# Row sums of four gathered embedding tables: element-wise adds in place of a reduction per batch, clears moved to GpSimd, counting started ahead of the first MLP layer

## What was changed

Batches are now ordered table by table (10 batches of 5 rows of each bag) where they went round the 4 tables. The reduction of each batch (5 rows to 1, then an add to the pooled sum) becomes one element-wise add of the whole batch to an accumulator of the same size: the first batch of a table is only kept in its buffer, the second is added to it, and after the tenth the accumulator is reduced across once. A buffer is free when its add is done; the buffer of a table's first batch together with that of its second. The clear of the raw table buffers leaves DVE for GpSimd, in ten smaller pieces that cover only columns no load fills, and only the loads from the tail pieces on wait for it. The clear of the pooled sums is gone. The gather indices are loaded second. TensorE counts four groups ahead of the first layer of the MLP and two more behind each of its four parts, ScalarE copies in the same order.

```diff
--- before.py
+++ after.py
@@ -50,6 +51,7 @@
     PARTS = [[(0, P)] if PIECE[c + 1] <= LAST else [(0, P - 16), (P - 16, P - 1)] for c in range(NC)]
     WIDE = max(b - a for a, b in zip(PIECE, PIECE[1:])) * E
     RAW, SMALL = 10, 9
+    TAIL = PIECE.index(LAST)
     PACE = [NG + NG // 2, 2 * NG, 2 * NG + NG // 2]
     SPLIT_AT = {(1, 1): 0, (2, 2): 1, (3, 4): 2, (3, 5): 3, (0, 0): 4, (0, 1): 5, (0, 3): 6}
     JOIN_AT = (0, 2)
@@ -60,7 +62,8 @@
     KD, KH, KF = DD // P, HID // P, ALL * E // P
     GJ = 5
     GN = NSLOT * GJ
-    NSUM = G * BAG // GJ
+    NSTEP = BAG // GJ
+    NSUM = G * NSTEP
     NGB = 3
     MAGIC = 1.5 * 2.0 ** 23
     assert BAG % GJ == 0 and BAG <= HALF and ROWS % 2 == 0 and len(PIECE) == NC + 1
@@ -107,7 +110,7 @@
         g_row = sb("gather_row", [P, G * NSLOT * BAG], i32)
         g_rows = sb("gathered_rows", [P, NGB * GN * E], fp32)
         g_buf = [g_rows[:, i * GN * E:(i + 1) * GN * E].rearrange("p (s j e) -> p s j e", s=NSLOT, j=GJ) for i in range(NGB)]
-        g_sum = sb("gathered_sum", [P, NSLOT, E], fp32)
+        g_acc = sb("gathered_added", [P, NSLOT, GJ, E], fp32)
         g_pool = sb("gathered_pooled", [P, G // 2, NSLOT * 2 * E], fp32)
         ramp = sb("ramp", [P, P], bf16)
         ident = sb("ident", [P, P], fp32)
@@ -161,8 +164,8 @@
         g_idx_loaded = sem("gather_index_loaded")
         rows_ready = sem("rows_ready")
         gathered = [sem(f"gathered{i}") for i in range(NGB)]
-        g_summed = sem("gathered_rows_summed")
-        g_added = sem("gather_added")
+        g_added = sem("gathered_rows_added")
+        g_summed = sem("gathered_table_summed")
         spilled = sem("spilled")
         back_loaded = sem("sums_loaded_back")
         layer1_loaded = sem("layer1_loaded")
@@ -180,6 +183,10 @@
         def loads_until(n):
             return sum(16 * len(PARTS[x % NC]) for x in range(n % RAW, n + 1, RAW))
 
+        def adds_until(n):
+            g, step = divmod(n, NSTEP)
+            return g * (NSTEP - 1) + max(step, 1)
+
         def wait_used(engine, n):
             t, c = divmod(n, NC)
             if c < NC - 1:
@@ -206,10 +213,10 @@
                 sp.dma_start(idx[:, :], bag_index[t, :, :]).then_inc(index_loaded, 16)
 
             load_index(0)
+            sp.dma_start(g_row[:, :], gather_index[:, :]).then_inc(g_idx_loaded, 16)
             with nc.allow_non_contiguous_dma(reason="bias columns, once"):
                 for dst, src in ((xT, dense_T), (w_d1, d_w1T)):
                     sp.dma_start(dst, src.rearrange("(k p) n -> p k n", p=P)).then_inc(layer1_loaded, 16)
-                sp.dma_start(g_row[:, :], gather_index[:, :]).then_inc(g_idx_loaded, 16)
                 for dst, src in ((w_d2, d_w2T.rearrange("(k p) n -> p k n", p=P)),
                                  (b_d1[:, :], d_b1.rearrange("(k p) -> p k", p=P)),
                                  (b_d2[:, :], d_b2.rearrange("(p n) -> p n", n=1)),
@@ -217,8 +224,9 @@
                                  (b_o2[:, :], o_b2.rearrange("(p n) -> p n", n=1)),
                                  (w_o2[:, :], o_w2T.rearrange("(k p) n -> p (k n)", p=P))):
                     sp.dma_start(dst, src).then_inc(dense_loaded, 16)
-            sp.wait_ge(tails_zero, 1)
             for c in range(NC):
+                if c == TAIL:
+                    sp.wait_ge(tails_zero, RAW)
                 load_piece(c)
             load_index(1)
             sp.dma_start(w_dense[:, :], o_w1T[0:E, :]).then_inc(weights_loaded, 16)
@@ -233,7 +241,7 @@
                     load_piece((t + 1) * NC + c)
                 if t < T - 2:
                     load_index(t + 2)
-            sp.wait_ge(g_summed, NSUM)
+            sp.wait_ge(g_added, adds_until(NSUM - 1))
             sp.dma_start(w_b, o_w1T[E + KA * P:, :].rearrange("(k p) n -> p k n", p=P)).then_inc(weights_loaded, 16)
             sp.wait_ge(slot_done, (T - 1) * NSLOT)
             sp.dma_start(w_a, o_w1T[E:E + KA * P, :].rearrange("(k p) n -> p k n", p=P)).then_inc(weights_loaded, 16)
@@ -252,11 +260,17 @@
             pool.wait_ge(constants, 2)
             nc.gpsimd.affine_select(out=ident[:, :], in_=ident[:, :], compare_op=ALU.not_equal, fill=1.0,
                                     base=0, pattern=[[-1, P]], channel_multiplier=1).then_inc(constants, 1)
+            pool.wait_ge(constants, 3)
+            for n in range(RAW):
+                c = n % NC
+                w = 0 if c >= TAIL else (PIECE[c + 1] - PIECE[c]) * E
+                nc.gpsimd.memset(raw[n][P - 32:P, w:], 0.0).then_inc(tails_zero, 1)
+                pool.wait_ge(tails_zero, n + 1)
             pool.wait_ge(rows_ready, G)
             for n in range(NSUM):
-                step, g = divmod(n, G)
+                g, step = divmod(n, NSTEP)
                 if n >= NGB:
-                    pool.wait_ge(g_summed, n - NGB + 1)
+                    pool.wait_ge(g_added, adds_until(n - NGB))
                 for x in range(GN):
                     s, j = divmod(x, GJ)
                     c = (g * NSLOT + s) * BAG + step * GJ + j
@@ -310,15 +324,26 @@
                 dve.wait_ge(rest_ready, n + 1)
                 nc.vector.tensor_tensor(last, left, second, ALU.subtract).then_inc(table_split, 1)
 
-            def sum_gathered(n):
-                m, i = divmod(n, 2)
+            def add_gathered(n):
+                g, step = divmod(n, NSTEP)
+                if step == 0:
+                    return
                 dve.wait_ge(gathered[n % NGB], (n // NGB + 1) * (16 * GN))
-                dve.wait_ge(g_added, n + 1)
-                nc.vector.tensor_reduce(g_sum[:, :, :], g_buf[n % NGB][:, :, :, :].rearrange("p s j e -> p s e j"),
-                                        AX.X, ALU.add).then_inc(g_summed, 1)
-                dve.wait_ge(g_summed, n + 1)
-                pooled = g_pool[:, m % (G // 2), :].rearrange("p (s i e) -> p s i e", s=NSLOT, i=2)[:, :, i, :]
-                nc.vector.tensor_tensor(pooled, pooled, g_sum[:, :, :], ALU.add).then_inc(g_added, 1)
+                if step == 1:
+                    dve.wait_ge(gathered[(n - 1) % NGB], ((n - 1) // NGB + 1) * (16 * GN))
+                    if g >= 1:
+                        dve.wait_ge(g_summed, g)
+                    before = g_buf[(n - 1) % NGB]
+                else:
+                    dve.wait_ge(g_added, adds_until(n) - 1)
+                    before = g_acc
+                nc.vector.tensor_tensor(g_acc[:, :, :, :], before[:, :, :, :], g_buf[n % NGB][:, :, :, :], ALU.add
+                                        ).then_inc(g_added, 1)
+                if step == NSTEP - 1:
+                    dve.wait_ge(g_added, adds_until(n))
+                    pooled = g_pool[:, g // 2, :].rearrange("p (s i e) -> p s i e", s=NSLOT, i=2)[:, :, g % 2, :]
+                    nc.vector.tensor_reduce(pooled, g_acc[:, :, :, :].rearrange("p s j e -> p s e j"), AX.X, ALU.add
+                                            ).then_inc(g_summed, 1)
 
             def join_halves(t):
                 i = t % 2
@@ -342,12 +367,10 @@
                         if (k, p) == JOIN_AT and t >= 1:
                             join_halves(t - 1)
                         if (k, p) in SUM_AT and 1 <= t <= NSUM // 2:
-                            sum_gathered(2 * (t - 1) + SUM_AT.index((k, p)))
+                            add_gathered(2 * (t - 1) + SUM_AT.index((k, p)))
                         if not last and (k, p) == INDEX_AT:
                             split_index(t + 1)
 
-            nc.vector.memset(raw_all[P - 32:P, :], 0.0).then_inc(tails_zero, 1)
-            nc.vector.memset(g_pool[:, :, :], 0.0).then_inc(g_added, 1)
             dve.wait_ge(constants, 1)
             split_index(0)
             dve.wait_ge(g_idx_loaded, 16)
@@ -390,17 +413,16 @@
                 nc.scalar.activation(half_sum[i * HALF:(i + 1) * HALF, :], ps_acc[i][(1 - i) * HALF:(2 - i) * HALF, :],
                                      ACT.Copy).then_inc(half_ready, 1)
 
+            for n in range(4):
+                copy_counts(0, n)
             act.wait_ge(dense_loaded, 6 * 16)
             for m in range(KH):
-                if m == KH - 1:
-                    for n in range(2):
-                        copy_counts(0, n)
                 relu(h_d[:, m, :], ps_acc[m % 2][:, :], b_d1[:, m:m + 1], m + 1)
-            for n in range(2, 3 + KH):
+                for n in range(4 + 2 * m, 6 + 2 * m):
+                    copy_counts(0, n)
+            for n in range(4 + 2 * KH, NG):
                 copy_counts(0, n)
             relu(dense_x[:, :], ps_acc[KH % 2][0:E, :], b_d2[:, :], KH + 1)
-            for n in range(3 + KH, NG):
-                copy_counts(0, n)
             for t in range(T):
                 for n in range(NG, GT):
                     copy_counts(t, n)
@@ -459,7 +481,7 @@
             def transpose_gathered(x):
                 if x == 0:
                     pe.wait_ge(constants, 3)
-                    pe.wait_ge(g_added, NSUM + 1)
```

(16 more changed lines are left out.)

## What the kernel has to compute

```python
def _mlp(x, w1, b1, w2, b2):
    h = jax.nn.relu(x @ w1.T + b1)
    return jax.nn.relu(h @ w2.T + b2)
dense_x = _mlp(dense_features, d_w1, d_b1, d_w2, d_b2)           # 512 x 512 -> 512 -> 64
pooled = jax.vmap(lambda tbl, idx: jnp.take(tbl, idx, axis=0).sum(axis=1))(emb_tables, sparse_features)
emb_x = jnp.transpose(pooled, (1, 0, 2)).reshape(B, -1)          # 26 tables of 12500 x 64, batch 512, bags of 50
features = jnp.concatenate([dense_x, emb_x], axis=1)
logits = _mlp(features, o_w1, o_b1, o_w2, o_b2)                  # 1728 -> 512 -> 1
```

## Baseline

| | before |
|---|---|
| time, median of 3 runs | 1349.93 us (1348.29 to 1351.59) |
| time of the profiled execution | 1351.51 us |
| its span | 1349.6 us |
| granted TensorE clock, mean | 0.982 |
| PE busy | 1239.1 us (92%) |
| DVE busy | 1239.8 us (92%) |
| ACT busy | 1066.3 us (79%) |
| POOL busy | 918.0 us (68%) |
| chain that ended last | DVE 46%, PE 43%, issue 9% |
| DVE one-hots (L294), both forms | 468.7 + 380.5 us |
| DVE table splits (L309, L311) | 166.9 + 168.1 us |
| DVE sums of gathered batches (L317), 40 | 96.8 us |
| POOL indirect DMAs (L263), 800 | 917.1 us busy, 276.1 us idle before them |

### Its profile

How to read it: one execution, slowest core, us unless ns; L and a number is a source line. 1 busy time by engine, 2 the same in 40 slices (tenths; PEclk the granted TensorE clock), 3 DMA queues, 4 the chain that set the end, 5 groups by cost and what they waited for, 6 DMA issues and landing times.

```text
span 1349.6 us, 80068 instructions
## 1 busy us (share of the span) xinstructions
PE 1239.1 (92%) x37304; PEld 1068.9 (79%) x37304; DVE 1239.8 (92%) x1716; ACT 1066.3 (79%) x1177; POOL 918.0 (68%) x807
## 2 busy tenths in 40 slices
PE   6899898999999999899898998999989999898998
PEld 2788787888888789788787888888878888787943
DVE  6999998999999999999999999999999999999500
ACT  3789787888888879798897888988879888887801
POOL 4873778777777777777777777777777877730000
PEclk9899999999999999899999999999999999999999
DMA  6232424324243232433324243232432424325020
GB/s 198 64 85 56 107 66 108 89 75 99 53 133 80 72 85 75 105 76 106 85 67 111 69 107 85 75 99 66 120 85 68 93 69 123 86 62 159 6 77 1
DMA packets 60104, 116.11 MB, mean 86 GB/s; under 512 B 19073, under 2 KB 21889, under 8 KB 59776
## 3 DMA queue, kind: packets, MB, share of 16 engines
q1 hardware_dynamic: 34176, 84.73, 21.6%
q0 software_dynamic: 25600, 26.27, 10.6%
HBM read 108.30 MB, written 2.62 MB: 82 GB/s over the span
## 4 chain that ended last, share of the span: by engine, by line
DVE 46%; PE 43%; issue 9%; ACT 1%; DMA 1%; SPq 0%; DVEq 0%
DVE onehots L294 29%; PE ps_pooled L451 27%; PE ps_counts L432 11%; DVE table_rest L309 7%; DVE gathered_sum L317 5%; PE ps_counts L469 4%; DVE table_last_part L311 2%; PE ps_pooled L469 2%; ACT counts L379 1%; DVE lo_twice L279 1%; DVE pooled_stage L329 1%; DMA counts<-d_w1T 1%; DVE gathered_pooled L321 0%; DVE hi_twice L276 0%; DVE quotient L273 0%
## 5 line engine op out<-in xcount | busy, mean ns | idle before, releaser
L379 ACT ACTIVATE counts<-ps_counts 128x980 bf16<-128x980 f32 (+1 forms) x1144 | 1045.5, 984 | 196.1 <-PE ps_counts L432 178.3
L263 POOL DMA_INDIRECT gathered_rows<-tables,gather_row x800 | 917.1, 1146 | 276.1 <-issue 242.9
L451 PE MATMUL ps_pooled<-counts,table_rest 128*64 128x128 bf16 x8624 | 854.2, 223 | 12.6 <-issue 12.4
L451 PE MATMUL ps_pooled<-counts,table_raw 128*64 128x128 bf16 x8624 | 833.3, 223 | 18.7 <-issue 16.1
L451 PE MATMUL ps_pooled<-counts,table_last_part 128*64 128x128 bf16 x8624 | 818.3, 221 | 8.1 <-issue 7.8
L451 PEld LDWEIGHTS ps_pooled<-counts,table_raw 128*64 128x64 bf16 x8624 | 724.0, 111 | 70.1 <-issue 16.9
L451 PEld LDWEIGHTS ps_pooled<-counts,table_rest 128*64 128x64 bf16 x8624 | 744.9, 111 | 14.8 <-issue 14.6
L451 PEld LDWEIGHTS ps_pooled<-counts,table_last_part 128*64 128x64 bf16 x8624 | 740.7, 112 | 13.1 <-issue 12.8
L294 DVE TENSOR_TENSOR onehots<-hi_twice,ramp 128x1280 bf16<-128x1280 bf16 (+1 forms) x616 | 468.7, 761 | 22.7 <-PE ps_counts L432 22.4
L432 PE MATMUL ps_counts<-onehots 50*128 50x98 bf16 x11264 | 374.4, 206 | 55.8 <-DVE onehots L294 27.1
L294 DVE TENSOR_TENSOR onehots<-lo_twice,ramp 128x980 bf16<-128x980 bf16 (+1 forms) x616 | 380.5, 618 | 0.0
(11 more groups left out here) (31 smaller groups left out, 111.9 us busy)
## 6 DMA issues: line engine op xcount, KB each, us to landing
table_raw<-tables SPq DMA_DIRECT2D x88, 448.0 KB
table_raw<-tables SPq DMA_DIRECT2D x44, 416.0 KB
gathered_rows<-tables,gather_row POOLq DMA_INDIRECT x800
table_raw<-tables SPq DMA_DIRECT2D x22, 336.0 KB
index<-bag_index SPq DMA_DIRECT2D x22, 128.0 KB
table_raw<-tables SPq DMA_DIRECT2D x44, 60.0 KB
pooled_spill<-pooled_stage SPq DMA_DIRECT2D x10, 256.0 KB
counts<-pooled_spill SPq DMA_DIRECT2D x1, 2560.0 KB, 10.6
```

Source lines behind the costliest of these rows:

```text
L263: nc.gpsimd.indirect_dma_start(g_buf[n % NGB][:, s, j, :], None, tables.rearrange("t v e -> (t v) e"), bass.IndirectOffsetOnAxis(g_row[:, ...
L379: nc.scalar.activation(out, src, ACT.Copy).then_inc(counts_ready, 1)
L451: last = nc.tensor.matmul(ps_acc[t % 2][h:h + HALF, k * SLOT:(k + 1) * SLOT], part[x][:, w:w + E], cnt[:, l, :], start=(n < 2), stop=(n >= ...
```

## Expected

DVE bounded the kernel before; GpSimd was to bind after: on at 127 us, 37 x 29.0 to near 1200, gathers summed by about 1206.5, then 128 us: about 1335. Predicted 1336 us, 1325 to 1346 (8 in 10).

## Timing with the edit

Change in run time: +1.1%.

The changed kernel took 1366.63 us (median of 5 runs, 1362.34 to 1369.46), the kernel before in the same comparison 1351.03 us: a ratio of 1.0113, 95% interval 1.0085 to 1.0141. It is slower by 1.1%; 1336 us was forecast.

What follows compares the result with a forecast made beforehand.

Steps and rivals of the forecast that it cites:

- GpSimd will bind: Gathers of tables 1 to 20: two batches take 58 us, more than DVE's table; DVE catches up at about table 7.
- 29.0 us per batch, with 0.1 us for the adds: GpSimd's gathers: 37 batches keep 29.0 us each; adds may hold GpSimd up by 0.1 us per batch, 4 us in all.
- The way to slower that the prediction named: Every add holds GpSimd for all its 1.5 us, 1.1 us more per batch, end about 1375 us; slower given 0.07.
- The start gains about 6 us: Start of the kernel: the 8.59 us memset leaves DVE, and its first split moves from 36.51 to about 30 us.
- The later release of the first buffers: First batch's buffer comes free only at the second sum's place of table 1, about 125.4 us; GpSimd goes on at 127.
- What follows the last sum stays 128 us: End of the kernel: what follows the summing of the gathers keeps its 128 us.
- A table of 54.4 us without the gathers: DVE in tables 1 to 20: shorter adds take 2.7 us from most tables, from 57.1 to about 54.4 us.

## Afterwards

### Why the prediction was wrong

**The main cause.** The element-wise adds of 1280 fp32 columns hold GpSimd's indirect DMA issues up, which the reductions in their place did not, and GpSimd's issues had become what sets the end. An issue that began with an add took 2.28 us, one beside a reduction 0.94 us. With the adds a batch of 20 issues took 29.70 us where it had taken 28.99 us, 26 us over the 37 batches behind the first three. With the adds cut to 4 of 64 columns, and all else of the change kept, a batch took 29.11 us and the kernel 1342.54 us, against 1366.63 us. With the reductions put back, which also freed the first buffers 10.1 us earlier, it took 1345.93 us, below the 1351.39 us of before.

**GpSimd will bind: right.** It was argued that two batches of 29.0 us need more than the 57.1 us that a table took, so that a faster DVE runs into the gathers at about table 7 and then waits for every odd batch. DVE first waited for rows in table 9, from there on for every odd batch, and the chain that ended last is 64% GpSimd.

**The step that failed: 29.0 us per batch, with 0.1 us for the adds.** The prediction took GpSimd's pace over from the kernel before, as if it did not depend on what DVE executes, and named 4 us for the adds in all; its forecast, 1336 us against a sum of 1335 us without them, took in hardly any of that. The measured term is 26 us. A row for it lay on the table: an issue of the kernel before that began 0.08 us into a split of 1.09 us (which reads an fp32 tensor and the upper halves of it as bf16, both from SBUF) took 1.82 us against 1.01 us, so that it ended 0.81 us after the split.

```profile
132.82 1.09 DVE L311 TENSOR_TENSOR table_last_part<-table_rest 128x896 bf16<-128x896 f32 x1
```

By that row an issue that begins with an add of 1.5 us takes about 2.3 us (an estimate). The missing row was its counterpart: two issues beside the 2.44 us reduction took 0.94 and 0.95 us. Read together they say that an add can hold an issue for nearly its own length, where the reduction holds none. The way to slower that the prediction named was this mechanism, with every add holding GpSimd in full; it was sized at 1.1 us per batch and 1375 us, and came to 0.7 us and 1366.6 us; 22 of the 36 adds caught an issue near their start. On SBUF, the Trainium skill ("SBUF — State Buffer", section "Who interferes with whom") says that a DVE instruction with two SBUF inputs contends with a GpSimd instruction that reads SBUF, and that `tensor_reduce` on this chip never does. The traces agree: 2.28 us for an issue begun with an add, 0.94 us beside a reduction; the issues' row numbers lie in SBUF.

**The start gains about 6 us: right.** The first split came 5.4 us earlier, and the kernel with the reductions put back was 5.5 us faster than before; that this gain is the start's alone was not tested.

**The later release of the first buffers: right, 2.3 us too small.** After its first three batches GpSimd has to wait for a free buffer. It went on at 122.31 us before, was to go on at 127 us, and went on at 129.31 us. With the first add moved one place forward it went on at 117.45 us and the kernel took 1355.19 us, 11.4 us less, so the move from 122.31 us costs as well; but that kernel is still slower than before, at 29.66 us per batch.

**What follows the last sum stays 128 us: wrong by 5 us.** From the last sum to the end it took 133.1 us. The two windows below are the stretch from TensorE's first count behind the last sum to the first matmul that uses the weights kept in the gather buffers, in the kernel before and in the changed one (columns: the stretch; its length; busy time and instructions of PE, PEld, DVE, ACT and POOL; granted clock; share and rate of the DMA):

```profile
1222.98:1297.40 74.42, 67.84 (x1997) 58.60 (x1998) 45.38 (x66) 48.86 (x54) 0.00 (x0) 0.98 0.34 109
```

```profile
1235.57:1315.10 79.53, 72.53 (x1997) 61.12 (x1998) 45.63 (x66) 49.00 (x54) 0.00 (x0) 0.91 0.32 103
```

The stretch with the same 1997 matmuls took 5.1 us longer, at a mean granted clock of 0.91 against 0.98. Two places make this up, in both of which the clock was granted at the lower of its two levels (1.2 GHz): 0.50 from 1235.57 to 1239.88 us and from 1306.00 to 1311.60 us, 1.00 in the same places of the kernel before. The first is the beginning of the stretch. TensorE had waited 6.70 us there for the one-hots that DVE wrote after its last add (0.30 us before):

```profile
1235.57 1.00 PE L454 MATMUL ps_counts<-onehots 50*128 50x98 bf16 x20 [6.70 <-DVE onehots L308]
```

In the chain the first 42 matmuls with a table then take 2.38 us, later ones 1.29 us, and about 2 us are lost.

```profile
1235.57 1.00 PE ps_counts L454 x20
1236.56 2.38 PE ps_pooled L473 x42
...
1269.86 1.29 PE ps_pooled L473 x42
```

With the reductions put back TensorE waited 0.7 us there, and the first 42 took 1.30 us; that the idle time caused the fall is read from this and from the order, not tested alone. The second place is the beginning of the last layers. The first 14 matmuls took 6.4 us in the kernel before and 9.4 us in the changed one, 3 us more:

```profile
1291.11 1.09 PE L469 MATMUL ps_counts<-dense_x,weight_o_dense 64*128 64x512 f32 x2 [0.80 <-issue]
1292.13 5.42 PE L469 MATMUL ps_counts<-counts,table_raw 128*128 128x512 f32 x12
```

```profile
1305.85 2.04 PE L491 MATMUL ps_counts<-dense_x,weight_o_dense 64*128 64x512 f32 x2 [0.86 <-issue]
1307.82 7.43 PE L491 MATMUL ps_counts<-counts,table_raw 128*128 128x512 f32 x12
```

TensorE had been idle hardly longer ahead of it than in the kernel before (2.66 us in two gaps against 2.33 us), so what brought this second fall stays open.

**A table of 54.4 us without the gathers: too short, though it did not set the end.** Without its reductions DVE was to need 54.4 us for a table. From the second place of table 1 to that of table 9, before the first wait for rows, a table took (578.79 - 127.55) / 8 = 56.4 us, 1.0 us less than the 57.4 us that the kernel before took per table there. DVE then waited for TensorE's counts instead: 45.0 us over the run against 22.4 us before. Over the eight tables the waits grew from 5.6 to 16.4 us, 1.3 us per table, so about half of the 2.7 us taken from DVE's table went into them: TensorE was close behind.

### What to carry to other kernels

An engine that isn't the bottleneck but has little slack has to be costed under the new mix of instructions, not at its old pace: here a lead of 21.5 us was all that hid GpSimd's gathers. When an instruction of DVE is exchanged for a shorter one, look at what other engines do beside each of the two: the time of an indirect DMA's issue that begins in it tells in one row whether it leaves GpSimd alone. And when buffers are few, count when the first ones come free; with GpSimd's stream setting the end, a first release 11.9 us earlier brought 11.4 us here.

### What the runs showed that was not expected

The hold is not one of the fp32 adds alone. The bf16 one-hots, which also have two inputs in SBUF, hold an issue by the same measure: of the 468 issues of the changed kernel that began in a one-hot with 0.15 us or more to go, 460 ended 0.79 to 0.85 us after it. They only cost less, as a one-hot is over after 0.35 to 0.82 us, so that an issue that begins right with one takes 1.62 us and one that begins with an add 2.28 us. Most issues beside one-hots took 1.01 us: with the 0.30 us to the next issue that is 1.31 us, the time of a pair of one-hots, so that issue after issue begins just before a one-hot ends. The reduction, with its one input, gave GpSimd 2.4 us without a hold; exchanging it for an add took that away and put a hold of up to 1.5 us in its place.

Four issues in the kernel with the reductions back took 3.37 to 3.56 us; each began just behind the reduction of a table's first batch, and each ended 0.81 to 0.82 us after the first instruction of splitting an index, so it was held through four one-hots on end. With the first add moved forward there was one more, of 3.38 us, just behind that add. Why these five were not let go at the end of one one-hot, as nearly all others were, stays open.
